# Two folding DMAs instead of one, five GpSimd adds instead of six, and x1 added by TensorE

## The edit

Five things change in layer 1. GpSimd issues a second accumulating DMA (`fold_pair`) that adds product 4 onto product 5. GpSimd makes five adds instead of six, in another order: it adds the upper products (7+8, 6+7) of the chunk before, then 2+3, issues the first DMA of this chunk, and only then makes the last two adds of the chunk before. The round of zeros and ScalarE's `seed` go; TensorE adds x1 by a round of matmuls with an identity (fp32), and the bias goes into ScalarE's eviction. ScalarE squares before it negates. VectorE makes `prelu`, `inverse` and `leaky` at later places of its turn.

```diff
-    ADDS = 6
+    ADDS = 5
...
-            def fold_last(j):
+            def fold_pair(j):
+                until(pool, products, j, TAPS, 6)
+                pool.sem_inc(joining)
+                pool.dma_start(prod[:, j % 2, 5], prod[:, j % 2, 4], accum_op=ALU.add).then_inc(paired[j % 2], 16)
+
+            def fold_upper(j):
                 p = [prod[:, j % 2, k] for k in range(TAPS)]
-                until(pool, products, j, TAPS, 6)
-                add(p[4], p[4], p[5])
-                until(pool, products, j, TAPS, 8)
+                until(pool, products, j, TAPS, 9)
+                add(p[7], p[7], p[8])
+                until(pool, added, j, ADDS, 1)
                 add(p[6], p[6], p[7])
-                until(pool, products, j, TAPS, 9)
-                until(pool, added, j, ADDS, 2)
-                add(p[6], p[6], p[8])
+                until_of_two(pool, joined, j, 16)
+                add(p[2], p[2], p[3])
 
             def fold_rest(j):
                 p = [prod[:, j % 2, k] for k in range(TAPS)]
-                until_of_two(pool, joined, j, 16)
-                add(p[2], p[2], p[3])
-                until(pool, added, j, ADDS, 3)
-                add(p[4], p[4], p[6])
+                until(pool, added, j, ADDS, 2)
+                until_of_two(pool, paired, j, 16)
+                add(p[5], p[5], p[6])
                 if there(j - 2):
                     until(pool, conv1_done, j - 2, 1, 1)
-                until(pool, added, j, ADDS, 5)
-                add(z[:, j % 2, :, PAD:PAD + W], p[2], p[4])
+                until(pool, added, j, ADDS, 4)
+                add(z[:, j % 2, :, PAD:PAD + W], p[2], p[5])
 
             def turn(j):
                 if there(j - 1):
+                    fold_upper(j - 1)
+                if there(j):
+                    fold_four(j)
+                if there(j - 1):
                     fold_rest(j - 1)
+                if there(j):
+                    fold_pair(j)
                 if there(j + LEAD + 1):
                     add_x(j + LEAD + 1)
-                if there(j):
-                    fold_four(j)
-                    fold_last(j)
...
-                nc.scalar.activation(fin[:, j % 2].rearrange("p t h w -> p t (h w)"), acc[:, :, 0:HR * W], ACT.Copy).then_inc(fin_ready, 1)
-
-            def seed(j):
...
+                nc.scalar.activation(fin[:, j % 2].rearrange("p t h w -> p t (h w)"), acc[:, :, 0:HR * W], ACT.Identity,
+                                     bias=P_BIAS2).then_inc(fin_ready, 1)
...
+                if there(a - 1):
+                    square(a - 1)
                 if there(a):
                     negated(a)
-                if there(j - 2):
-                    seed(j - 2)
-                if there(a - 1):
-                    square(a - 1)
...
                 if there(j - 2):
                     if k < 2:
                         until_of_two(dve, joined, j - 2, 16)
+                    elif k == 4:
+                        until_of_two(dve, paired, j - 2, 16)
                     else:
-                        until(dve, added, j - 2, ADDS, {2: 6, 3: 4, 4: 6, 5: 1, 6: 5, 7: 2, 8: 3}[k])
+                        until(dve, added, j - 2, ADDS, {2: 5, 3: 3, 5: 5, 6: 4, 7: 2, 8: 1}[k])
...
-                    if k == 2 and ahead:
-                        prelu(a)
                     if k == 4 and normed:
                         sum_squares(a - 1)
+                    if k == 5 and normed:
+                        inverse(a - 1)
                     if k == 6 and normed:
-                        inverse(a - 1)
                         norm_filter(a - 1)
...
-                    if k == 5 and there(j - 1):
+                    if k == 7 and there(j - 1):
                         leaky(j - 1)
...
+                    if k == 8 and ahead:
+                        prelu(a)
...
-            def open_acc(j):
+            def conv1(j, d):
...
+                if d < 0:
                     until(pe, fin_ready, j - 1, 1, 1)
...
                 for t, (lo, hi) in enumerate(HALVES):
                     for g, (olo, ohi) in enumerate(HALVES):
-                        i = nc.tensor.matmul(acc[olo:ohi, t, 0:HR * W], w2t[lo:hi, d, :],
-                                             z[lo:hi, j % 2, HR * g:HR * g + HR, d:d + W], start=False, stop=d == FW - 1)
+                        top = q * ROWS + 1 + HR * g
+                        i = nc.tensor.matmul(acc[olo:ohi, t, 0:HR * W], eye[lo:hi, :] if d < 0 else w2t[lo:hi, d, :],
+                                             x1[lo:hi, slot, top:top + HR, 1:W + 1] if d < 0 else
+                                             z[lo:hi, j % 2, HR * g:HR * g + HR, d:d + W], start=d < 0, stop=d == FW - 1)
...
-            CONV = {3: (0,), 4: (1, 2), 5: (3,), 6: (4, 5), 7: (6,), 8: (7, 8)}
+            CONV = {1: (-1,), 2: (0,), 3: (1, 2,), 4: (3,), 5: (4,), 6: (5, 6,), 7: (7,), 8: (8,)}
```

More of the change, by code:

```diff
@@ L108, in build @@
         sel = sbuf("sel", [128, TAPS, 128], bf16)
-        zeros = sbuf("zeros", [128, HR * W], bf16)
+        eye = sbuf("eye", [128, C])
         swbd = sbuf("swbd", [128, SROW])
@@ L155, in build @@
         joined = [sem(f"joined{i}") for i in range(2)]
+        paired = [sem(f"paired{i}") for i in range(2)]
         out_stored = [sem(f"out_stored{i}") for i in range(2)]
@@ L168, in build @@
         wide_ready, products, added = sem("wide_ready"), sem("products"), sem("added")
-        leaky_done, opened, seeded = sem("leaky_done"), sem("opened"), sem("seeded")
+        leaky_done = sem("leaky_done")
         conv1_done, fin_ready = sem("conv1_done"), sem("fin_ready")
@@ L422, in constants @@
                 nc.scalar.activation(ident[:, :], ident_f[:, :], ACT.Copy).then_inc(setup_ready, 1)
+                for lo, hi in HALVES:
+                    nc.scalar.activation(eye[lo:hi, :], ident_f[lo:hi, lo:hi], ACT.Copy)
                 nc.scalar.activation(sel[:, :, :], sel_f[:, :, :], ACT.Copy).then_inc(setup_ready, 1)
@@ L455, in negated @@
                 until(act, products, j - RING + 1, TAPS, TAPS)
-                until(act, seeded, j - RING, 1, 1)
+                until(act, conv1_done, j - RING, 1, 1)
                 nc.scalar.activation(x1[:, slot, q * ROWS + 1:q * ROWS + ROWS + 1, 1:W + 1], xin[:, j % 2], ACT.Relu,
@@ L626, in clear @@
             def clear():
-                nc.vector.memset(zeros[:, :], 0.0)
                 link(nc.vector.memset(cw1r[:, :, :], 0.0))
@@ L724, in leaky @@
             def leaky(j):
-                until(dve, added, j, ADDS, 6)
+                until(dve, added, j, ADDS, 5)
                 rows = z[:, j % 2, :, PAD:PAD + W]
@@ L752, in turn @@
                         product(j, k)
-                    if k == 2 and ahead:
-                        prelu(a)
                     if k == 4 and normed:
                         sum_squares(a - 1)
+                    if k == 5 and normed:
+                        inverse(a - 1)
                     if k == 6 and normed:
-                        inverse(a - 1)
                         norm_filter(a - 1)
+                    if k == 6 and cf:
+                        cf_deviation((j + 1) // PER)
                     if k == 7 and normed:
                         rest_part(a - 1)
[L762 to L767, removed]
-                    if k == 5 and there(j - 1):
+                    if k == 7 and there(j - 1):
                         leaky(j - 1)
@@ L771, in turn @@
                         cf_inverse((j + 1) // PER)
+                    if k == 8 and normed:
+                        low_part(a - 1)
+                    if k == 8 and ahead:
+                        prelu(a)
+                    if k == 8 and a % PER == PER - 1 and ahead:
+                        sum_image(a // PER)
                     if k == 8 and cf:
@@ L850, in spread_tap @@
                 i.then_inc(wide_ready, 1)
-            def open_acc(j):
-                if there(j - 1):
+            def conv1(j, d):
+                slot, q = place(j)
+                if d < 0:
                     until(pe, fin_ready, j - 1, 1, 1)
[L856 to L861, removed]
                 if d == 0:
                     until(pe, leaky_done, j, 1, 1)
-                    until(pe, seeded, j, 1, 1)
                 for t, (lo, hi) in enumerate(HALVES):
                     for g, (olo, ohi) in enumerate(HALVES):
-                        i = nc.tensor.matmul(acc[olo:ohi, t, 0:HR * W], w2t[lo:hi, d, :],
-                                             z[lo:hi, j % 2, HR * g:HR * g + HR, d:d + W], start=False, stop=d == FW - 1)
+                        top = q * ROWS + 1 + HR * g
+                        i = nc.tensor.matmul(acc[olo:ohi, t, 0:HR * W], eye[lo:hi, :] if d < 0 else w2t[lo:hi, d, :],
+                                             x1[lo:hi, slot, top:top + HR, 1:W + 1] if d < 0 else
+                                             z[lo:hi, j % 2, HR * g:HR * g + HR, d:d + W], start=d < 0, stop=d == FW - 1)
```

(2 more changed lines are left out.)

## The computation

```python
s  = filter_norm(einsum('bchw,tc->bthw', x, sw) + sb)    # nine taps for each pixel
cf = filter_norm(relu(mean(x) @ cw1.T + cb1) @ cw2.T + cb2)  # nine taps for each channel
xp = pad(x, 1)
out = 0
for idx in range(9):
    i, j = idx // 3, idx % 3
    out = out + xp[:, :, i:i+H, j:j+W] * s[:, idx] * cf[:, :, idx]
a = where(out >= 0, out, 0.1 * out)                      # leaky
y = conv(a, w2)            # 64 -> 64 channels, filter 1 x 9, zero padding 4
return x + y + b2
```

## The kernel as it stood

| what | value |
|---|---|
| median of three runs | 4571.31 us |
| the profiled execution | 4565.79 us, its span 4564.0 us |
| TensorE busy | 3816.3 us (84%) |
| VectorE busy | 3275.7 us (72%) |
| GpSimd busy | 3547.4 us (78%) |
| ScalarE busy | 2080.9 us (46%) |
| chain that ended last | DMA 56%, GpSimd 30%, issue 7%, TensorE 3%, ScalarE 2%, VectorE 1% |
| its largest part | DMA prod<-prod, 48% of the span |
| granted TensorE clock, mean | 0.815 |

### One profiled run, no edit

The page is one execution under the profiler, slowest core; times in us unless marked ns, Lnnn a source line. Parts: engine busy times, 40 slices in busy tenths (PEclk is TensorE's granted clock), DMA queues, the critical chain, the costliest instruction groups (busy, mean ns, idle before and its releaser), DMA issues.

```text
span 4564.0 us, 94801 instructions
## 1 busy us (share of the span) xinstructions
PE 3816.3 (84%) x39110; PEld 1888.2 (41%) x39110; DVE 3275.7 (72%) x4470; ACT 2080.9 (46%) x3591; POOL 3547.4 (78%) x2284
## 2 busy tenths in 40 slices
PE   7998488888888888888888888888888888888887
PEld 4666334333433334434343343443333333333333
DVE  5666477777777777777777777777777777777775
ACT  7998334434434444444443444443444434443432
POOL 4222288888888888888888888888888888888887
PEclk9999577888778787787877877878888888878888
DMA  9998455555556555555555555555655555555543
GB/s 306 374 370 324 75 109 119 115 112 117 121 110 123 115 114 123 110 119 118 115 123 111 118 117 111 118 119 112 121 114 113 123 111 117 118 112 112 121 98 86
DMA packets 221838, 623.69 MB, mean 137 GB/s; under 512 B 38400, under 2 KB 124448, under 8 KB 221408
## 3 DMA queue, kind: packets, MB, share of 16 engines
q0 software_dynamic: 83040, 360.38, 41.6%
q1 hardware_dynamic: 138368, 257.26, 17.7%
HBM read 257.86 MB, written 154.14 MB: 90 GB/s over the span
## 4 chain that ended last, share of the span: by engine, by line
DMA 56%; POOL 30%; issue 7%; PE 3%; ACT 2%; DVE 1%; SPq 0%; POOLq 0%; ACTq 0%; DVEq 0%
DMA prod<-prod 48%; POOL prod L359 21%; POOL xin L350 5%; POOL z L359 4%; DMA prod<-in_x 3%; DMA conv_sums<-prod 3%; PE banks L869 2%; DMA xin<-in_x 1%; PE banks L791 1%; ACT prod L416 1%; ACT x L407 1%; ACT banks L514 0%; DVE col L642 0%; ACT xin L449 0%; DVE prod L720 0%
## 5 line engine op out<-in xcount | busy, mean ns | idle before, releaser
L359 POOL TENSOR_TENSOR prod<-prod 128x896 f32<-128x896 f32 x1120 | 2563.5, 2449 | 566.3 <-DMA prod<-prod 525.1
L720 DVE SCALAR_TENSOR_TENSOR prod<-x,cfn,banks 128x896 f32<-128x896 f32 x2016 | 2295.8, 1143 | 753.3 <-PE banks L848 717.6
L869 PE MATMUL banks<-z,w2t 64*64 64x448 f32 x16128 | 2254.2, 666 | 147.0 <-ACT banks L514 146.1
L869 PEld LDWEIGHTS banks<-z,w2t 64*64 64x64 f32 x16128 | 731.9, 164 | 987.5 <-issue 924.5
L848 PE MATMUL banks<-ut,sel 54*64 54x448 bf16 x8064 | 901.0, 428 | 268.8 <-DVE prod L720 267.0
L848 PEld LDWEIGHTS banks<-ut,sel 54*64 54x64 bf16 x8064 | 285.2, 120 | 920.3 <-DVE prod L720 519.9
L487 ACT ACTIVATE us<-banks 112x144 bf16<-112x144 f32 x224 | 65.5, 292 | 1216.3 <-DVE banks L692 1216.3
L514 ACT ACTIVATE banks<-x,par 64x448 f32<-64x448 f32 x896 | 567.5, 633 | 57.1 <-PE banks L858 42.0
L823 PEld LDWEIGHTS banks<-swbd,x 128*112 128x112 f32 x3584 | 447.6, 201 | 126.2 <-issue 126.2
L359 POOL TENSOR_TENSOR z<-prod 128x896 f32<-128x896 f32 x224 | 468.9, 2094 | 34.0 <-POOL prod L359 3.0
L823 PE MATMUL banks<-swbd,x 128*112 128x18 f32 x3584 | 492.6, 274 | 0.0
(11 more groups left out here) (125 smaller groups left out, 2108.4 us busy)
## 6 DMA issues: line engine op xcount, KB each, us to landing
prod<-prod POOLq DMA_DIRECT2D x224, 896.0 KB, 10.1
prod<-in_x SPq DMA_DIRECT2D x224, 448.0 KB, 5.8
xin<-in_x POOLq DMA_DIRECT2D x448, 224.0 KB, 4.9
out<-fin SPq DMA_DIRECT2D x448, 224.0 KB, 5.8
conv_sums<-prod POOLq DMA_DIRECT2D x224, 224.0 KB, 5.3
iin<-conv_sums SPq DMA_DIRECT2D x224, 224.0 KB, 2.5
fin<-in_L_conv_w SPq DMA_DIRECT2D x2, 144.0 KB, 10.2
z<-in_L_conv_w POOLq DMA_DIRECT2D x2, 144.0 KB, 8.6
```

Source lines behind the costliest of these rows:

```text
L359: nc.gpsimd.tensor_tensor(dst, a, b, ALU.add).then_inc(added, 1)
L720: nc.vector.scalar_tensor_tensor(prod[:, j % 2, k], x1[:, slot, q * ROWS + k // K:q * ROWS + k // K + ROWS, k % K:k % K + W], cfn[:, slot, ...
L869: i = nc.tensor.matmul(acc[olo:ohi, t, 0:HR * W], w2t[lo:hi, d, :], z[lo:hi, j % 2, HR * g:HR * g + HR, d:d + W], start=False, stop=d == F ...
```

## On the chip

Change in run time: +8.4%.

The changed kernel takes 4951.9 us, the median of four runs (4946.03 to 4954.57), against 4567.53 us for the kernel before on the same chips: a ratio of 1.0842, 95% interval 1.0821 to 1.0864. It is 384 us slower, 8.4%.

What follows compares the result with a forecast made beforehand. With the DMA and GpSimd ring cut, TensorE and its waits with VectorE were to bound layer 1 at 16.0 us a turn. Over 224 turns 1.15 us less is 258 us: 4571 - 258 = 4313, say 4310 us, between 4160 and 4490.

Steps and rivals of the forecast that it cites:

- the ring of folding DMA and GpSimd: Layer 1's chain of folding DMA, GpSimd adds, issue and x transfers: 17.15 us a turn, forecast to fall to about 12.1 us.
- TensorE comes to 15.4 us: TensorE's work per layer 1 turn: 14.7 us busy, plus 1.1 for the identity round, less 0.38 for the zeros.
- about 0.6 us more: Forecast waits of TensorE and VectorE for each other at two buffers, per layer 1 turn, bringing 15.4 us to 16.0 us.
- one turn of 17.15 us: Layer 1 turn of the kernel before, read from 2311.72 to 2328.87 us, from which the forecast took its saving.
- busy share of 0.857: TensorE's busy share in the profiled stretch of the kernel before, taken as 14.7 us a turn.
- The clock taken as a constant 0.80: TensorE's granted clock in the profiled stretch, 0.80, at which its 14.7 us of busy time a turn was counted.
- The identity round at 1.1 us: TensorE's added round in layer 1, priced as a ninth of the convolution's 10.3 us a turn: 1.1 us.
- The way to a slower end that was named: Both folding DMAs share a queue with x transfers, the first takes about 15 us: ring 17.5 us, about 4650 us; slower 0.11.
- the 4310 us of the forecast: Expected time of the whole changed kernel, between 4160 and 4490 us, with faster at 0.86.

## Afterwards

### Why the prediction was wrong

**The main cause.** The changed kernel is slower because its turn has become a ring of TensorE's whole turn and the end of VectorE's, in which TensorE idles 3.0 to 3.8 us until `leaky`, the ninth product and `prelu` are done, and then runs mostly about 10 us of a turn of 19.5 us at half clock. Two runs show it. With 40 matmuls of no use in that wait, in five turns of seven and with nothing else changed, the time fell from 4951.9 to 4586.5 us, and the granted clock behind the wait was 1.00 instead of 0.50. With `prelu` back behind the third product, and everything else left as changed, it fell to 4692.6 us, and TensorE's wait at the turn's edge from 3.2 to 2.5 us. Neither the late `prelu` nor the half clock is dear by itself: with `prelu` late in the kernel before, such a wait was there too (2.5 us a turn) and the time rose by 31 us only (one run).

**The forecast that the ring of folding DMA and GpSimd is cut: right.** The folding DMA had 48% of the chain and has none now; it lands after 6.4 us instead of 10.1, and GpSimd sits idle about 5 us a turn. Nothing of this became time, since GpSimd only changed whom it waits for: it now waits for VectorE's products, and they wait for TensorE.

**The step that failed: "TensorE comes to 15.4 us, and it and VectorE wait for each other at two buffers, about 0.6 us more: 16.0 us a turn".** This took the engines' busy times at the mean clock as the bound of a turn, put 0.6 us for their waits for each other without a row that gives it, and gave the order of VectorE's work no price. Measured, the turn is 19.50 us on average: by the busy share from 2000 to 2300 us TensorE works 16.3 us of it where 15.4 were forecast, and idles 3.2 where 0.6 were. The diff said that `leaky` and `prelu` move behind the eighth and ninth product. The timeline of the kernel before said what that means (L678 is `prelu`, L706 the last part of the spatial filter, L820 TensorE's work at the turn's edge):

```profile
2303.29 1.15 DVE L678 SCALAR_TENSOR_TENSOR x<-x,col,xin 128x896 f32<-128x896 f32 x1
...
2305.92 1.15 DVE L720 SCALAR_TENSOR_TENSOR prod<-x,cfn,banks 128x896 f32<-128x896 f32 x1 [0.42 <-PE banks L848]
...
2309.22 1.15 DVE L720 SCALAR_TENSOR_TENSOR prod<-x,cfn,banks 128x896 f32<-128x896 f32 x1 [1.94 <-PE banks L848]
...
2315.63 0.30 DVE L706 TENSOR_TENSOR us<-banks,us 112x144 bf16<-112x144 f32 x1
...
2316.08 0.47 PE L820 MATMUL banks<-sbwide,ones 1*112 1x144 f32 x2 [1.06 <-DVE us L706]
```

Early in a turn VectorE waits for TensorE's taps, so that `prelu` was nearly free there, and late in a turn TensorE is ahead and VectorE is what holds it, so that 2.2 us of moved work (1.14 and 1.08) go straight into TensorE's wait at the turn's edge. From 2000 us on that wait was 1.1 us a turn and became 3.2.

The sum also took one turn of 17.15 us as the turn of the kernel before, where the mean was 17.80; by the mean, the same busy share of 0.857 is 15.3 us of TensorE and not 14.7. That is small beside the rest.

**The clock taken as a constant 0.80: the other half of that step.** The mean of 0.80 was a mix of full and half clock within each turn: in the kernel before, 6 us at 0.51 and then 6 at 1.00:

```profile
2303.00:2309.00 6.00, 5.45 (x40) 2.26 (x40) 3.86 (x6) 2.81 (x6) 4.52 (x3) 0.51 0.37 110
2309.00:2315.00 6.00, 5.58 (x68) 2.02 (x60) 5.39 (x8) 0.59 (x3) 6.00 (x6) 1.00 0.45 61
```

With the longer wait at the edge the slow part was longer too, 10.6 us at 0.53 in the turn shown. As an estimate from the mean clocks of 2000 to 2300 us (0.80, 0.76 and 0.86), TensorE spent 7.1 us of a turn at half clock in the kernel before, 9.4 in the changed kernel and 5.0 with the matmuls in the wait. Those won back 351 to 365 us; as they take the slow part below that of the kernel before, this is more than the price of the slow part that the change added. In the kernel before the same matmuls raised the mean clock to 0.871 and won nothing (4601.4 against 4544.9 us): there another ring held the turn.

**The identity round at 1.1 us: mis-sized.** It lies in the slow part of the turn and takes 391.5 us over 224 turns, 1.75 us a turn. In place of zeros and `seed` it added 0.49 us a turn, about 100 us, to the kernel before with late `prelu` (single runs). In the changed kernel its price is open: TensorE runs without a gap around it, so it is at most 1.4 us a turn, an estimate from its 1.75 less 0.4 for the zeros. The run that was to tell, the changed kernel with zeros and `seed` put back, took 5438.0 us, since ScalarE's new order holds `seed` back and TensorE waits 3.0 us a turn for it.

**The way to a slower end that was named, folding DMAs landing after 15 us: not what happened.** They landed sooner than before. But transfers do hold a second ring behind the first. The x transfers, now issued last in GpSimd's turn, land 6.4 us after issue instead of 4.9, and 7.4 where `prelu` is early and the clock kept up; with both, the clock was 1.00 and a turn was still 18.3 us, the time 4685.3 us. With the matmuls and late `prelu` it was 4586.5 us. So the 4310 us of the forecast were not there behind the clock either: early `prelu` needs the x transfers early, and the new order of GpSimd issues them late. The chain of waits shows this ring; no run moved the transfers. The Trainium skill ("DMA: Bandwidth & Descriptors", section "Issuing engines are not separate DMA queues") says that transfers of all issuing engines run on the same 16 DMA engines and interleave; longer landing times of the same 224 KB beside one more folding DMA agree with it, though no run here took that DMA alone away.

**What stays open.** What the identity round costs in the changed kernel, and how the 263 us (257 with each taken against the kernel before on its own chip) between the kernel before with late `prelu` and identity round (4688.9 us, one run) and the changed kernel (4951.9 us) divide among late `leaky`, ScalarE's new order, the second DMA and the order of the adds, was not measured.

### What to carry to other kernels

When a diff moves one instruction of an in-order engine, ask at its old and its new place which engine is ahead there: the same 1.1 us costs little where its engine waits anyway, and is a wait of the other engine where it does not. A mean clock is not a constant to work with: look at which part of a turn is slow and what idle time stands ahead of it, and price the clock only if TensorE is in the ring that holds the turn. And cutting one ring is worth no more than the distance to the next; write down each engine's order with the edges between them, transfers included, and go around it once for each ring before adding up busy times.

### What the runs showed of the hardware

Work of no use made the kernel faster: 40 matmuls of 112 columns, 2.14 us of TensorE, in a wait of about 3 us kept the granted clock at 1.00 through the next 8.4 us, where after 3.0 us of idling it was 0.50 for 9.3 us. Each of the 155 waits so filled had thus cost about 2.3 us more than its own length (an estimate, 351 to 365 us over 155). In the kernel before, a wait of 1.1 us a turn did not keep the clock up either: 6 us of a turn ran at 0.51. The same 896 KB accumulating transfer within on-chip memory landed after 10.1 us when it was issued right behind the two x transfers, and after 6.4 us when it was issued apart from them.
